# Four raw weight buffers, two of them over x, in a routed expert kernel on one core

**Trace summary.** One profiled execution on the slowest core, in us unless ns is written; L12 is line 12 of the kernel. 1 busy time (PEld: TensorE's weight loads), 2 busy tenths in 40 slices (PEclk: granted clock), 3 DMA queues, 4 the chain that ended last, 5 costly groups with the idle time before them and its releaser, 6 DMA issues.

```text
span 608.2 us, 15230 instructions
## 1 busy us (share of the span) xinstructions
PE 546.2 (90%) x2926; PEld 461.9 (76%) x2927; DVE 462.8 (76%) x1297; ACT 385.5 (63%) x847; POOL 291.0 (48%) x343
## 2 busy tenths in 40 slices
PE   3899999999999977589999999999999999989970
PEld 2668777777777767378888888888888988877860
DVE  1899999999999996568677777777677677767730
ACT  4367777777777654056767766666676667566640
POOL 6354777677777735213434433333535335253433
PEclk9999999999999987599999999999999999999995
DMA  6369886777666424567789999897988889879765
GB/s 204 93 223 314 279 291 211 271 242 232 218 222 225 188 104 161 171 225 238 207 233 279 287 262 230 241 263 193 289 227 243 224 216 287 197 211 269 128 117 67
DMA packets 55364, 133.50 MB, mean 219 GB/s; under 512 B 6368, under 2 KB 10592, under 8 KB 51232
## 3 DMA queue, kind: packets, MB, share of 16 engines
q1 hardware_dynamic: 26448, 71.84, 35.0%
q0 software_dynamic: 16640, 38.28, 28.7%
q10 hardware_dynamic: 12240, 22.98, 12.2%
HBM read 79.75 MB, written 53.33 MB: 219 GB/s over the span
## 4 chain that ended last, share of the span: by engine, by line
issue 14%; DMA 13%; PE 10%; ACTq 6%; DVE 6%; ACT 5%; DVEq 3%; POOLq 2%; POOL 1%; SPq 0%
DMA out<-kv,row_now 12%; PE Y L686 5%; PE bank L713 4%; DVE w_gu L1104 3%; ACT w_gu L823 3%; ACTq L902 2%; DVEq L1310 1%; POOLq L518 1%; ACT kv L899 1%; PE Y L676 1%; ACTq L921 1%; POOL out L525 1%; PE bank L706 1%; DVE w_dn L1113 1%; DVEq L1104 1%
## 5 line engine op out<-in xcount | busy, mean ns | idle before, releaser
L525 POOL DMA_INDIRECT out<-kv,row_now x80 | 129.6, 1620 | 222.0 <-DMA out<-kv,row_now 134.3
L686 PE MATMUL Y<-w_gu,xtT 128*128 x960 | 188.6, 345 | 2.7 <-DVE w_gu L1104 1.2
L562 PE MATMUL Y<-kv,toep 128*128 128x288 f32 x640 | 170.0, 417 | 10.0 <-DVE terms L1005 8.6
L686 PEld LDWEIGHTS Y<-w_gu,xtT 128*128 128x128 f32 x960 | 164.6, 189 | 5.3 <-issue 4.6
L562 PEld LDWEIGHTS Y<-kv,toep 128*128 128x128 f32 x640 | 118.3, 192 | 49.9 <-DVE terms L1005 11.1
L713 PE MATMUL bank<-w_dn,hidT 128*128 x400 | 126.2, 418 | 10.7 <-issue 5.1
L469 POOL TENSOR_TENSOR kv<-ctx_sb 128x256 f32<-128x256 f32 x128 | 75.5, 618 | 47.0 <-DVE attnT L1031 40.0
L490 POOL DMA_INDIRECT slot_rows<-xn,row_u x64 | 65.8, 1028 | 38.4 <-issue 15.9
L713 PEld LDWEIGHTS bank<-w_dn,hidT 128*128 128x128 f32 x400 | 66.6, 188 | 22.8 <-issue 17.1
L1104 DVE TENSOR_TENSOR w_gu<-raw,w_gu (+1 forms) x64 | 58.6, 956 | 28.7 <-ACT w_gu L823 27.0
L1288 DVE TENSOR_TENSOR xtT<-Y,xtT 128x512 fp32r<-128x512 f32 x81 | 55.8, 689 | 26.9 <-ACT xtT L885 24.2
(11 more groups left out here) (145 smaller groups left out, 702.1 us busy)
## 6 DMA issues: line engine op xcount, KB each, us to landing
raw<-weights SPq DMA_DIRECT2D x32, 1024.0 KB
kv<-slot_rows ACTq DMA_DIRECT2D x85, 264.0 KB
toep<-taps_d SPq DMA_DIRECT2D x32, 256.0 KB
slot_rows<-pad_rows SPq DMA_DIRECT2D x8, 792.0 KB
ctx_sb<-ctx_t SPq DMA_DIRECT2D x32, 192.0 KB
out<-xr SPq DMA_DIRECT2D x16, 256.0 KB
raw<-down_rest SPq DMA_DIRECT2D x32, 128.0 KB
slot_rows<-pad_rows SPq DMA_DIRECT2D x6, 528.0 KB
```

Source lines behind the costliest of these rows:

```text
L525: g.indirect_dma_start(out=out[:, :], out_offset=bass.IndirectOffsetOnAxis(ap=row_now[u][:, 0:1], axis=0), in_=yt[u][:, :], in_offset=None ...
L562: mm = nc.tensor.matmul(Y[:, lo, 0:NPAIR], toep[par * HPT + hp][:, (lo - m) * P:(lo - m + 1) * P], kv[par * HPT + hp][:, m, :], start=(m = ...
L686: return nc.tensor.matmul(o, xtT[u % 2][x_part][:, c * P:(c + 1) * P], w_gu[w_part][:, bass.ds(slot, 1), c * GU:(c + 1) * GU].rearrange("p ...
```

**Starting point.**

| what | value |
|---|---|
| time, median of 3 runs | 611.77 us (611.45 to 615.68) |
| the profiled execution: its time, and the span of its profile | 609.92 us, 608.2 us |
| TensorE busy | 546.2 us, 90% of the span |
| VectorE busy | 462.8 us, 76% |
| ScalarE busy | 385.5 us, 63% |
| GpSimd busy | 291.0 us, 48% |
| bytes moved by DMA | 133.50 MB, 219 GB/s over the span |
| mean granted TensorE clock | 0.967 of full |

**Computes.**

```python
# attention: 32 heads of 8; c is ctx_2048, q is layernorm(x)
kv = einsum('bhil,bhjl->bijhl', c, c)
y = irfft(rfft(kv, 2 * L) * rfft(ssm_kernel, 2 * L))[..., :L] + kv * D
x = x + einsum('bijhl,bhil->bjhl', y, q)
# experts: hidden 512, inner 192, E = 32, top 4
h_in = layernorm(x)
rw, sel = top_k(softmax(h_in @ router_w.T), 4);  rw = rw / sum(rw)
for e in range(32):
    h = silu(h_in @ gate_w[e].T) * (h_in @ up_w[e].T)
    acc += where(sel == e, rw, 0).sum(-1)[:, None] * (h @ down_w[e].T)
x = x + acc
```

**Modification.** There are four raw buffers. raw and xr now lie in one tensor: buffers 0 and 1 in room of their own, buffers 2 and 3 over the first ten row tiles of xr. Experts 2 and 3 are loaded into these at attention tile 14, after the stores of row tiles 0 to 12 have landed and row tiles 0 to 11 are normalised. In the expert stage SyncE reloads a buffer when its expert is split, now for the expert four ahead, not two. The weights lie in DRAM as four pieces of 2 KB for each partition, not as one of 8 KB. ScalarE rounds the weights of the next expert and hidT of tile t-1 before it issues the next load of a row tile, not after. VectorE makes hidT's remainder between the two halves of the gate and up split.

```diff
@@ -57,6 +57,7 @@
 REGIONS = E + 4
 ROWS = REGIONS * REGION
 RING = 2
+RAW_RING = 4
 DN_RING = 3
 U_BITS = 2
 FIELD_BITS = 6
@@ -108,7 +109,9 @@
         router_sb = sb("router_sb", [P, NL, E])
-        xr = sb("xr", [P, NT, L])
+        raw_and_xr = sb("raw_and_xr", [P, RING * WEIGHTS + NT * L])
+        raw = raw_and_xr[:, 0:RAW_RING * WEIGHTS].rearrange("p (r n) -> p r n", n=WEIGHTS)
+        xr = raw_and_xr[:, RING * WEIGHTS:].rearrange("p (t l) -> p t l", l=L)
         ctx_sb = [sb(f"ctx_sb{n}", [P, NL * B, KEXT]) for n in range(KV_RING)]
         toep = [sb(f"toep{n}", [P, L]) for n in range(KV_RING)]
         kv = [sb(f"kv{n}", [P, NL, NPAIR]) for n in range(KV_RING)]
@@ -344,7 +346,7 @@
                 load_toep(i, hp, par)
             def load_expert(e, slot):
-                sp.dma_start(raw[:, slot, 0:WHOLE], weights[bass.ds(e, 1)].rearrange("o p n -> (o p) n")).then_inc(s_raw[slot], 16)
+                sp.dma_start(raw[:, slot, 0:WHOLE].rearrange("p (c n) -> p c n", n=L), weights[bass.ds(e, 1)].rearrange("o c p n -> p (o c) n")).then_inc(s_raw[slot], 16)
                 sp.dma_start(raw[0:REST, slot, WHOLE:], down_rest[bass.ds(e, 1)].rearrange("o p n -> (o p) n")).then_inc(s_raw[slot], 16)
             def landed(slot, turn):
@@ -394,6 +396,12 @@
                 if is_at_least(i, 2):
                     store_x(i - 2)
                 if isinstance(i, int) and i >= NT - 2:
+                    if i == NT - 2:
+
+                        sp.wait_ge(s_out, (NT - 3) * 16 + 16)
+                        sp.wait_ge(s_xn2, NT - 4)
+                        for e in range(RING, RAW_RING):
+                            load_expert(e, e)
                     return
                 for hp in range(HPT):
@@ -403,19 +411,20 @@
                 if isinstance(i, int):
                     load_later(i)
             over_tiles(sp, body)
-            for slot in range(RING - 1):
-                landed(slot, 0)
             store_x(NT - 2)
             store_x(NT - 1)
-
-
-            with sp.Fori(1, E // RING) as n:
-                for slot in range(RING):
-                    landed((slot - 1) % RING, n if slot else n - 1)
-                    sp.wait_ge(s_gu_lo, (n - 1) * RING + (slot + 1))
-                    sp.wait_ge(s_dn_lo, (n - 1) * RING + (slot + 1))
-                    load_expert(n * RING + slot, slot)
-            landed(RING - 1, E // RING - 1)
+            for slot in range(RAW_RING):
+                landed(slot, 0)
+
+
+            with sp.Fori(1, E // RAW_RING) as n:
+                for slot in range(RAW_RING):
+                    sp.wait_ge(s_gu_lo, (n - 1) * RAW_RING + (slot + 1))
+                    sp.wait_ge(s_dn_lo, (n - 1) * RAW_RING + (slot + 1))
+                    load_expert(n * RAW_RING + slot, slot)
+                    if slot:
+                        landed(slot - 1, n)
+                landed(RAW_RING - 1, n)
         @block.gpsimd
@@ -820,13 +829,13 @@
                 act.wait_ge(s_raw_ready, e + 1)
                 hold(act, s_act_held)
                 for half in GU_HALVES:
-                    nc.scalar.activation(one(w_gu[HI], slot)[:, half], one(raw, e % RING)[:, half], ACT.Copy).then_inc(s_gu_hi, 1)
+                    nc.scalar.activation(one(w_gu[HI], slot)[:, half], one(raw, e % RAW_RING)[:, half], ACT.Copy).then_inc(s_gu_hi, 1)
             def split_dn_hi(e, slot):
                 act.wait_ge(s_raw_ready, e + 1)
                 hold(act, s_act_held)
-                nc.scalar.activation(one(w_dn[HI], slot), one(raw, e % RING)[:, NL * GU:], ACT.Copy).then_inc(s_dn_hi, 1)
+                nc.scalar.activation(one(w_dn[HI], slot), one(raw, e % RAW_RING)[:, NL * GU:], ACT.Copy).then_inc(s_dn_hi, 1)
             act.wait_ge(s_eps, 1)
@@ -924,14 +933,12 @@
                 if not early(t, 2):
                     act.wait_ge(s_hid, t - 1)
                 nc.scalar.activation(gate[u % 2][:, :], bank[2 + u % 2][:, 0:INTER], ACT.Silu).then_inc(s_gate, 1)
-                act.wait_ge(s_tile_rows, t + 2)
-                load_tile(t + 1 + U, (u + 1) % U, (word >> E_BITS).with_bounds(min_val=0, max_val=ROWS - P))
-
-
                 with act.If(following > 0):
                     split_gu_hi(following, following % RING)
                 if not early(t, 1):
                     hid_hi(t - 1, (u - 1) % U)
+                act.wait_ge(s_tile_rows, t + 2)
+                load_tile(t + 1 + U, (u + 1) % U, (word >> E_BITS).with_bounds(min_val=0, max_val=ROWS - P))
                 with act.If(following > 0):
                     if not early(t, 2):
                         act.wait_ge(s_y, t - 1)
@@ -1097,18 +1104,20 @@
                 dve.wait_ge(s_row_f, i + 1)
                 v.tensor_copy(row_u[m][:, :], row_f[:, :]).then_inc(s_rows, 1)
-            def split_gu_lo(e, slot):
-
-                for n, half in enumerate(GU_HALVES):
+            def split_gu_lo(e, slot, halves_of_it=(0, 1)):
+
+                for n in halves_of_it:
+                    half = GU_HALVES[n]
                     dve.wait_ge(s_gu_hi, e * len(GU_HALVES) + (n + 1))
-                    ins = v.tensor_tensor(one(w_gu[LO], slot)[:, half], one(raw, e % RING)[:, half],
+                    ins = v.tensor_tensor(one(w_gu[LO], slot)[:, half], one(raw, e % RAW_RING)[:, half],
                                           one(w_gu[HI], slot)[:, half].bitcast(F32), ALU.subtract)
-                ins.then_inc(s_gu_lo, 1)
+                if n == 1:
+                    ins.then_inc(s_gu_lo, 1)
             def split_dn_lo(e, slot):
                 dve.wait_ge(s_dn_hi, e + 1)
-                hi, down = one(w_dn[HI], slot), one(raw, e % RING)[:, NL * GU:]
+                hi, down = one(w_dn[HI], slot), one(raw, e % RAW_RING)[:, NL * GU:]
                 v.tensor_tensor(one(w_dn[LO], slot), down[:, 0:L], hi[:, 0:L].bitcast(F32), ALU.subtract)
                 v.tensor_tensor(hi[REST:, L:], down[0:REST, L:], hi[0:REST, L:].bitcast(F32), ALU.subtract).then_inc(s_dn_lo, 1)
@@ -1314,10 +1323,11 @@
                 v.tensor_tensor(hid[u % 2][:, 0:INTER], gate[u % 2][:, :], bank[2 + u % 2][:, INTER:GU], ALU.mult)
                 v.tensor_tensor(hid[u % 2][:, INTER:], gate[u % 2][:, P:], bank[2 + u % 2][:, INTER + P:GU], ALU.mult).then_inc(s_hid, 1)
                 with dve.If(following > 0):
-                    split_gu_lo(following, following % RING)
+                    split_gu_lo(following, following % RING, (0,))
                 if not early(t, 1):
                     hid_lo(t - 1, (u - 1) % U)
                 with dve.If(following > 0):
+                    split_gu_lo(following, following % RING, (1,))
                     split_dn_lo(following, following % DN_RING)
             over_routed(dve, routed)
             last_turn = dve.value_load(count_tab[:, :], min_val=MIN_TILES - U, max_val=MAX_TILES - U)
@@ -1351,7 +1361,7 @@
     gate_up = np.concatenate([rows(L0_ffn_gate_w), rows(L0_ffn_up_w)], axis=1)
     gate_up = gate_up.transpose(0, 2, 1).reshape(E, NL, P, GU).transpose(0, 2, 1, 3).reshape(E, P, NL * GU)
     down = rows(L0_ffn_down_w).transpose(0, 2, 1)
-    weights = np.concatenate([gate_up, down[:, 0:P]], axis=2)
+    weights = np.concatenate([gate_up, down[:, 0:P]], axis=2).reshape(E, P, WHOLE // L, L).transpose(0, 2, 1, 3)
     arrays = {"x_rows": x_rows, "ctx_t": c, "taps": taps, "skip_d": skip, "router_t": router,
               "weights": weights, "down_rest": down[:, P:]}
     arrays = {n: np.ascontiguousarray(a) for n, a in arrays.items()}
```

More of the change, by code:

```diff
@@ L172, in build @@
         count_tab = sb("count_tab", [1, 1], I32)
-        raw = sb("raw", [P, RING, WEIGHTS])
         w_gu = [sb(f"w_gu{n}", [P, RING, NL * GU], F32R) for n in (HI, LO)]
@@ L247, in build @@
         s_tab = sem("s_tab")
-        s_raw = [sem(f"s_raw{n}") for n in range(RING)]
+        s_raw = [sem(f"s_raw{n}") for n in range(RAW_RING)]
         s_raw_ready = sem("s_raw_ready")
@@ L443, in _ @@
             g.memset(pad_rows[:, :], 0.0).then_inc(s_setup, 1)
-            g.memset(raw[:, :, WHOLE:], 0.0).then_inc(s_setup, 1)
+            g.memset(raw[:, 0:RING, WHOLE:], 0.0).then_inc(s_setup, 1)
             pool.wait_ge(s_setup, 14)
```

**Forecast.** The prediction took TensorE to bound the expert stage. Gains of 3, 1 and half a microsecond, together 4.5 us off 611.8, gave a forecast of 607.5 us, with a range of 602 to 613 us.

**After the run.** Slower: a run takes 1.7% more time than it did.

| | before | after |
|---|---|---|
| time, median of 10 runs | 611.77 us (608.48 to 625.95) | 624.35 us (616.99 to 648.76) |
| profiled execution: time, span | 609.92 us, 608.2 us | 620.24 us, 618.6 us |
| TensorE busy, whole span | 546.2 us | 548.2 us |
| mean granted TensorE clock | 0.967 | 0.957 |

The ratio after to before is 1.0167, 95% interval 1.0111 to 1.0223: slower by 1.7%. Both kernels scatter by some per cent from run to run; the ratio and these two profiles leave disturbed runs out, the medians of the table don't.

The account below looks back on a forecast made before the run.

Parts of the forecast that it names:

- TensorE is the bound: Expert stage: TensorE was said to set the time, busy for 243.1 of 250 us from 300 to 550 us.
- mostly off the path: Other queues: 2 KB pieces let row adds and tile loads in sooner, but these hardly affect the time; no size given.
- Only 7.0 us there can be won by better feeding.: From 300 to 550 us in the expert stage: TensorE's idle time, 7.0 us, was taken as the most to win.
- Together 4.5 us off, from better feeding at the changes of expert.: Sum of the gains: 3 us from 300 to 550 us, 1 us from 250 to 300, half a microsecond after 550.
- Small pieces let the row adds in sooner.: Other DMA queues: with weights in 2 KB pieces, row adds and tile loads get in sooner; no size given.
- Slower if the small packets cost DMA time.: Weights' queue: small packets cost 9.0 us of all 16 engines, 620.8 us if passed on; slower by over 1%: chance 0.08.
- Four raw buffers remove almost nothing.: Expert stage, 300 to 550 us: raw weights come late for only 1.5 us, on ScalarE, so four buffers gain little.

**Why the prediction was wrong.**

**The main cause.** The chain of row adds on GpSimd is a second bound, right behind TensorE. It waits at each new expert until all earlier adds have landed. A gated step, from the start of the last add of one expert to the start of the first of the next, takes 7.62 us in the mean after the change and 7.28 before, which is 10.7 us in all 32 steps; the profiled spans differ by 10.4 us. In both kernels each of the 32 gated adds starts 1.1 to 2.2 us behind the last DMA packet of the add before it, so the steps are waits for landings. Where experts of two tiles follow each other the adds fall behind, ScalarE waits for a free one of the four buffers that hold finished down products (34.5 us of such waits from 300 to 550 us, none before), and TensorE stands idle for 13.7 us of that stretch instead of 7.0. Behind one gap of 4.56 us its granted clock was 0.50 of full for 5 us. The runs with half of each add left out show that the loss goes through this chain: with short adds the changed kernel takes 595.25 us and the kernel before 608.12, so the same change that costs 1.7% with full adds gains 2.1% with half of each. Half adds also ease the load on the DMA, but row adds are the only DMA that an engine of the changed kernel waits for from 300 to 550 us.

**"TensorE is the bound", and the row adds "mostly off the path".** This is the step that failed. TensorE was the bound of the kernel before, but the forecast stopped there and put the adds at nothing, because TensorE did not wait for them. They just kept pace. In the kernel before, the chain of work that ended last already went through them, with 41.7% of the time from 380 to 430 us (critical view, its line ends here), and from 300 to 550 us GpSimd, busy for 99.0 us, waited 120.0 us for their landing (waits view):

```profile
by line: DMA out<-kv,row_now 41.7%; issue 17.8%; PE Y L686 15.9%; PE bank L713 11.3%; POOLq L518 3.3%; ACT kv L899 2.8%; PE Y L676 2.6%; PE bank L706 2.2%; POOL out L525 2.0%; DVE w_gu L1104 1.9%; ACT w_gu L823 1.7%; DVEq L1310 1.1%; ACTq L
```

```profile
POOL out L525 <- DMA out<-kv,row_now: 120.0, 21, 7.5
```

An engine that is idle because each step waits for the last one to land has no spare rate. An expert of two tiles needs 1.86 us between its adds and a gated step, 8.1 us at a step of 6.2, and TensorE brought one every 8.1 to 8.6 us.

**"Only 7.0 us there can be won by better feeding."** Too low. With short adds the changed kernel executes 1,450 TensorE instructions from 300 to 550 us, the kernel before 1,392, that is 4.2% or about 10 us of the stretch, though the busy time differs only by 5.7 us. Idle time alone did not measure what better feeding could win.

**Together 4.5 us off, from better feeding at the changes of expert.** (611.8 less 4.5 is 607.3, not the 607.5 us forecast, which changes nothing.) The direction was right only where the adds leave room, and there the size was too small: with half of each add the change gained 12.9 us. With full adds TensorE ran into the adds, and the kernel took 624.35 us.

**Small pieces let the row adds in sooner.** With the weights in pieces of 2 KB as the only change the kernel took 612.60 us, ratio 0.9986, and the gated step was 7.40 us against 7.28: no sign that the adds got in sooner. The Trainium skill, "DMA: Bandwidth & Descriptors", section "Queues, rings and completion order", says that a DMA engine changes queues after a whole packet of several descriptors, typically 9 to 17. By that rule a packet of the same number of descriptors is over sooner with 2 KB pieces, and the adds would wait less. The mean steps don't agree, and no run here shows which queue an engine served next.

**Slower if the small packets cost DMA time.** This rival of the forecast had the right sign and a near size (620.8 us), and its price shows up: the weights' queue took 11.7 us more of 16 engines, against an estimate of 9.0. That the time came near is luck, as the DMA does not pass the price on by itself. With the small pieces alone that queue took 36.1% of 607.8 us, 219.4 us against 212.9, and the time did not rise.

**Four raw buffers remove almost nothing.** Their own wait was small, 1.5 us on ScalarE from 300 to 550 us, but they also take away what paced the loads. With two buffers each load of weights waited for the one before it to land (153.2 us of such waits on SyncE from 262 to 560 us, 47.0 after), and no two loads came less than 7.9 us apart; after, two come 5.6 us apart. With four buffers and 2 KB pieces, and ScalarE and VectorE in their old order, the kernel took 621.70 us, ratio 1.0148. With four buffers as the only change it took 620.28 us, and the interval, 0.968 to 1.053, decides nothing.

**What stays open.** Which part of the change lengthens the gated steps is not shown. Small pieces alone don't make the kernel slower (0.9986), and the new order on ScalarE and VectorE isn't needed: with it undone in the changed kernel the ratio is 1.0148, where the whole change has 1.0167. That leaves the four buffers, alone or together with the small pieces, as enough for nearly all of the loss, and the runs don't tell these two apart. With the order as the only change the interval is wide (0.9712 to 1.0515), and the one trace, in which the chain of adds lost 26.1 us, is of an execution far above that kernel's lowest. I read this as a chain at its limit that more than one disturbance can tip over; shown is that the loss goes through the chain, not whether it is a weight load beside an add that starts it.

**What to carry to other kernels.**

Before feeding the busiest engine better, work out the rate of every serial chain beside it, step by step and at its densest stretch, not its busy share: here 1.86 us plus a gated step of 6.2 us or more, the wait for a landing, against some 8 us of matmuls for each two-tile expert. When such a chain has no more than a few per cent of room, test the feeding change with the chain shortened as well; if only that version is faster, the chain is the next thing to work on.

**What the runs showed of the hardware.**

A gated step, from the start of one add to the start of the next that waits for its landing, costs far more than the moving of its rows: of 7.28 us in the kernel before, 2.36 us lie between the first and last packet of the last add, 3.62 before its first packet and 1.30 behind its last. With only half of the rows added, such steps in the changed kernel still took 4.8 to 6.6 us from 329 to 367 us (329.61 to 334.40, 359.92 to 366.47), where experts of two tiles follow each other. The Trainium skill, "DMA: Bandwidth & Descriptors", section "Anatomy of one DMA — SWDGE (gpsimd) path", puts the fixed cost of such a DMA at about 2.0 us; here 4.9 us lie outside the packets of a gated step, some of it queueing, and the measurement decides.

One idle gap of TensorE of 4.56 us was followed by 5 us at 0.50 of the clock, the 1.2 GHz level, and the 12 matmuls behind it took 4.20 us, where the same 12 ahead of it took 2.38.

Pieces of 2 KB, the same bytes as pieces of 8 KB, lengthened the burst of one load of weights (1,152 KB): it was 5.3 to 5.6 us with 8 KB pieces and 6.1 to 6.5 us with 2 KB pieces, beside the traffic of the other queues.
